# Three equal FFN column chunks, half-height bias matmuls and a rearranged input projection in a fused state-space and FFN kernel

### Which function is being tuned?

```python
h = s4d_kernel(log_dt, x, B, inv_A_real, A_imag, 1024)          # (64, 128, 1024)
h = concatenate([broadcast(cls_tok), h], axis=1)                # (64, 129, 1024)
h = h + attn(layernorm(h))
h = h + ffn(layernorm(h))
# attn(x):
xmid = gelu(x @ w_down.T + b_down)                              # 1024 -> 128
y = hydra(hydra(xmid))
h = xmid + alpha * xmid + (1 - alpha) * y
return x + h @ w_up.T + b_up                                    # 128 -> 1024
# hydra(u): z | xBC | dt2 = u @ in_w.T  (256 | 256 + 16 + 16 | 4 + 4)
#   xBC = silu(causal_conv(xBC, 7 taps) + conv_b); dt = softplus(dt2 + dt_bias)
#   y = ssm_scan forward + ssm_scan backward + xs * (xs @ fcD_w.T + D)
#   return rmsnorm(y * silu(z)) * norm_w @ out_w.T              # 256 -> 128
# ffn(x):
base_out = x @ base_W.T + base_b                                # 1024 -> 1024
probs = softmax(x @ router_W.T + router_b)                      # 15 logits
w = weight of each of 8 experts, from the top 8 probs
lora = ((x @ A.T) * w) @ B.T * 2.0                              # 1024 -> 8*16 -> 1024
return base_out + lora
```

### What was edited?

The 1168 output columns of the FFN (1024 base, 128 LoRA, 15 router and 1 of padding) are cut 392, 392 and 384 instead of 512, 512 and 144; the last 240 base columns share the bank of the LoRA and router columns. `add_base` takes those 240 columns out into `HB` once `route` is done, and their LoRA part follows in a third `lora` and `final`. Bias matmuls use 64 of the 128 rows, two of them on different halves into different banks. `up` writes two banks (`bT`, `bK`). The B and C projection is two matmuls with 64 output partitions, one for each layer's stream, side by side in the partitions 0 to 63 and 64 to 127; the buffers of its convolution hold 128 partitions of 128 elements instead of 48 of 256. The step-size columns go with the z projection, which writes 264 columns for each layer over a bank border. The lists of stages of all engines have a new order, shown in full for TensorE and in part for VectorE.

```diff
-    BCP = 48
-    BIAS_ROWS, BIAS_LO = 64, 32
+    C1, C2 = 392, 784
+    HC = HID - C2
+    BCP = 64
+    LOW, HIGH = slice(0, 64), slice(64, P)
...
-        wbc = sb("wbc", [P, BCP + 2 * NH])
-        wz = sb("wz", [P, DIN])
+        wbc = sb("wbc", [P, BCP])
+        wz = sb("wz", [P, DIN + 2 * NH])
...
-        banks = [keep.enter_context(nc.psum_tensor(f"bank{i}", [P, 512], F32)) for i in range(8)]
+        banks = [keep.enter_context(nc.psum_tensor(f"bank{i}", [P, 512], F32)) for i in range(5)]
+        bXYZ = keep.enter_context(nc.psum_tensor("bXYZ", [P, 1536], F32))
+        banks += [bXYZ[:, 512 * k:512 * (k + 1)] for k in range(3)]
...
-        CB = sb("CB", [BCP, 4, CS])
+        CB = sb("CB", [P, 2, CS])
...
-        CR = sb("CR", [BCP, 4, CS])
-        CM = sb("CM", [BCP, 3, 4, CS])
+        CR = sb("CR", [P, 2, CS])
+        CM = sb("CM", [P, 3, 2, CS])
...
-        bO = banks[0:2]
+        bO = banks[0:3]
         bR = banks[2]
+        SPLIT = (0, C1, C2, HID)
+        RH, RL = HC, HC + P
+        HT = slice(HC + FW - HID, HC + FW - HID + P)
         bK = banks[3]
         bT = banks[4]
         bX, bY, bZ = banks[5], banks[6], banks[7]
-        FC0 = 4 * CS + 16
+        FC0 = 2 * CS
+        ZW, Z0 = DIN + 2 * NH, 512 - CS * 4 - 2 * NH
+        zd = bXYZ[:, 512 + Z0:512 + Z0 + 2 * ZW].rearrange("p (a k) -> p a k", k=ZW)
...
                     def silu_z():
                         if H:
-                            wait(act, q, pin=3)
+                            wait(act, q, pin=3, dtc=1)
                             wait(act, r, yz=1)
-                            inc(act.activation(SZ[:, :], bZ[:, :], ACT.Silu), "sz")
...
                             wait(dve, td, up=h + 1, fetched=2)
                             wait_stored(dve, td - 2, p)
                             c = slice(HALF * h, HALF * (h + 1))
-                            inc(TT(HB[:, p, c], bT[:, :], T2[:, c], ALU.add), "h1")
...
                     def final(h):
                         if E:
                             wait(dve, te, o=h + 1)
-                            c = slice(HALF * h, HALF * (h + 1))
-                            inc(TT(HB[:, 1 - p, c], bO[h][:, :], HB[:, 1 - p, c], ALU.add), "fin")
-                    kernel_p()
+                            if h == 2:
+                                wait(dve, te, fin=1)
+                            c = slice(SPLIT[h], SPLIT[h + 1])
+                            inc(TT(HB[:, 1 - p, c], bO[h][:, 0:SPLIT[h + 1] - SPLIT[h]], HB[:, 1 - p, c], ALU.add), "fin")
+                    def add_base():
+                        if E:
+                            wait(dve, te, rt=1)
+                            inc(TT(HB[:, 1 - p, C2:HID], bR[:, 0:HC], HB[:, 1 - p, C2:HID], ALU.add), "fin")
                     gram(0)
                     gram(1)
-                    kernel_sum()
+                    kernel_p()
+                    skip_scale()
                     gram_forth()
                     gram_sum()
+                    kernel_sum()
                     mix_matrix()
                     shift_real()
-                    skip_scale()
...
                     decays_forth(0)
-                    decays_forth(1)
-                    split_lo(0)
                     final(0)
                     final(1)
+                    split_lo(0)
+                    decays_forth(1)
+                    final(2)
                     split_lo(1)
...
-                    def ffn(c0, c1, bank, ks, last=None):
+                    def ffn(c0, c1, bank, ks):
                         for k in ks:
                             for n, (xs_, ws) in enumerate(((XHI, w_hi), (XHI, w_lo), (XLO, w_hi))):
                                 ins = mm(bank[:, 0:c1 - c0], xs_[:, 1 - p, k, :], ws[:, k, c0:c1],
-                                         start=(c0 == HID and k == 0 and n == 0), stop=(last == k and n == 2))
+                                         start=(c0 == C2 and k == 0 and n == 0), stop=(c0 == C2 and k == KC - 1 and n == 2))
                         return ins
                     def route(a, b):
                         if E:
                             if a == 0:
                                 wait(pe, te, xlo=2)
-                                wait(pe, te - 1, hwl=1)
-                            ins = ffn(HID, FW, bR, range(a, b), last=KC - 1)
+                                wait(pe, te - 1, hwl=1, fin=4)
+                            ins = ffn(C2, FW, bR, range(a, b))
+                            if a == 0:
+                                mm(bR[:, 0:HC], row_sel[LOW, :], base_bias[LOW, C2:HID], start=False, stop=False)
                             if b == KC:
                                 inc(ins, "rt")
+                    def bias_base():
+                        if E:
+                            wait(pe, te - 1, fin=3)
+                            for h, half in enumerate((LOW, HIGH)):
+                                mm(bO[h][:, 0:C1], row_sel[half, :], base_bias[half, C1 * h:C1 * (h + 1)], start=True, stop=False)
                     def bases(h, a, b):
                         if E:
                             if a == 0:
                                 wait(pe, te, xlo=2)
-                                wait(pe, te - 1, fin=h + 1)
-                                mm(bO[h][:, :], row_sel[:, :], base_bias[:, HALF * h:HALF * (h + 1)], start=True, stop=False)
-                            ffn(HALF * h, HALF * (h + 1), bO[h], range(a, b))
+                            ffn(C1 * h, C1 * (h + 1), bO[h], range(a, b))
                     def turn_h():
                         if E:
-                            wait(pe, te, hw=1)
-                            inc(tr(bR[:, 256:256 + P], HW[:, :], ident[:, :]), "trh")
+                            wait(pe, te, hw=1, fin=1)
+                            inc(tr(bR[:, HT], HW[:, :], ident[:, :]), "trh")
                     def lora(h):
                         if E:
                             wait(pe, te, hwl=1)
-                            c = slice(HALF * h, HALF * (h + 1))
-                            mm(bO[h][:, :], HWS[:, 0, :], lb_hi[:, c], start=False, stop=False)
-                            mm(bO[h][:, :], HWS[:, 1, :], lb_hi[:, c], start=False, stop=False)
-                            inc(mm(bO[h][:, :], HWS[:, 0, :], lb_lo[:, c], start=False, stop=True), "o")
+                            c = slice(SPLIT[h], SPLIT[h + 1])
+                            o = bO[h][:, 0:SPLIT[h + 1] - SPLIT[h]]
+                            mm(o, HWS[:, 0, :], lb_hi[:, c], start=(h == 2), stop=False)
+                            mm(o, HWS[:, 1, :], lb_hi[:, c], start=False, stop=False)
+                            inc(mm(o, HWS[:, 0, :], lb_lo[:, c], start=False, stop=True), "o")
                     def up(h):
                         if D:
-                            if h == 0:
-                                wait(pe, td, gtl=1)
-                                bT_free(UP)
+                            wait(pe, td, gtl=1)
+                            c, bU = slice(HALF * h, HALF * (h + 1)), (bT, bK)[h]
+                            mm(bU[:, :], GTS[:, 0, :], wu_hi[:, c], start=False, stop=False)
+                            mm(bU[:, :], GTS[:, 1, :], wu_hi[:, c], start=False, stop=False)
+                            inc(mm(bU[:, :], GTS[:, 0, :], wu_lo[:, c], start=False, stop=True), "up")
+                    def bias_up():
+                        if D:
+                            bT_free(UP)
+                            if A:
+                                wait(pe, i, hev=4)
                             else:
-                                wait(pe, td, h1=1)
-                            c = slice(HALF * h, HALF * (h + 1))
-                            mm(bT[:, :], row_sel[:, :], up_bias[:, c], start=True, stop=False)
-                            mm(bT[:, :], GTS[:, 0, :], wu_hi[:, c], start=False, stop=False)
-                            mm(bT[:, :], GTS[:, 1, :], wu_hi[:, c], start=False, stop=False)
-                            inc(mm(bT[:, :], GTS[:, 0, :], wu_lo[:, c], start=False, stop=True), "up")
+                                wait(pe, min(i - 1, CLS), gelu=1)
+                            wait(pe, td - 1, h1=2)
+                            for h, half in enumerate((LOW, HIGH)):
+                                mm((bT, bK)[h][:, :], row_sel[half, :], up_bias[half, HALF * h:HALF * (h + 1)],
+                                   start=True, stop=False)
...
-                                mm(bY[:, 256 + 8 * a:264 + 8 * a], U[:, 1 - p, a, :], wbc[:, BCP:BCP + 2 * NH],
-                                   start=True, stop=True)
-                            inc(mm(bY[0:BCP, 0:256], wbc[:, 0:BCP], u, start=True, stop=True), "pin")
+                                ins = mm(bY[BCP * a:BCP * (a + 1), 0:2 * CS], wbc[:, :], U[:, 1 - p, a, :], start=True, stop=True)
+                            inc(ins, "pin")
...
                     def project_z():
```

(109 more changed lines are left out.)

89 lines of the change are left out of this document (45 added, 44 removed).

### What does the profiler show before the change?

How to read it: one execution, slowest core, us unless ns; L and a number is a source line. 1 busy time by engine, 2 the same in 40 slices (tenths; PEclk the granted TensorE clock), 3 DMA queues, 4 the chain that set the end, 5 groups by cost and what they waited for, 6 DMA issues and landing times.

```text
span 2315.8 us, 51899 instructions
## 1 busy us (share of the span) xinstructions
PE 2160.1 (93%) x14117; PEld 1805.7 (78%) x14117; DVE 1843.7 (80%) x4980; ACT 1527.5 (66%) x2921; POOL 1095.6 (47%) x1350
## 2 busy tenths in 40 slices
PE   2366999999999999999999999999999999999997
PEld 2245888888888888888888888888888888888776
DVE  8666788888888888888888888888888888887763
ACT  4465676667766677666777667676676766767552
POOL 5543554445544455444554445544455444554321
PEclk8577999999999999999999999999999999999999
DMA  5201111222112221122221222212222112221111
GB/s 150 65 26 36 56 51 47 64 64 64 50 46 64 64 64 58 37 64 64 64 61 35 64 64 64 63 34 61 64 64 64 35 60 64 64 64 38 62 40 34
DMA packets 90061, 132.61 MB, mean 57 GB/s; under 512 B 20379, under 2 KB 63559, under 8 KB 90006
## 3 DMA queue, kind: packets, MB, share of 16 engines
q1 hardware_dynamic: 87496, 126.12, 18.4%
q10 hardware_dynamic: 2510, 5.83, 0.8%
HBM read 55.17 MB, written 76.74 MB: 57 GB/s over the span
## 4 chain that ended last, share of the span: by engine, by line
issue 44%; PE 27%; POOL 9%; DVE 7%; ACT 6%; POOLq 1%; DVEq 0%; ACTq 0%
PE bank L1644 5%; PE bank L1545 5%; POOL CB L934 4%; PE bank L1600 3%; PE bank L1575 2%; DVE NF L1274 2%; ACT L1039 2%; POOL XD L885 2%; PE bank L1718 2%; PE bank L1702 2%; POOL RS L919 1%; PE bank L1577 1%; PE bank L1576 1%; POOL RS L898 1%; PE bank L1692 1%
## 5 line engine op out<-in xcount | busy, mean ns | idle before, releaser
L1545 PE MATMUL bank<-w_hi,XHI 128*128 128x512 f32 (+1 forms) x1560 | 623.0, 399 | 0.0
L1545 PE MATMUL bank<-w_lo,XHI 128*128 128x512 f32 (+1 forms) x1560 | 555.1, 356 | 0.0
L1545 PE MATMUL bank<-w_hi,XLO 128*128 128x512 f32 (+1 forms) x1560 | 554.6, 355 | 0.0
L1180 DVE SCALAR_TENSOR_TENSOR CX<-bank,cw,CX 128x252 f32<-128x252 f32 (+5 forms) x804 | 335.6, 459 | 62.2 <-ACT CX L977 62.0
L934 POOL TENSOR_TENSOR CB<-CB,CM 48x252 f32<-48x252 f32 (+5 forms) x402 | 293.1, 729 | 153.5 <-ACT CM L962 142.6
L1545 PEld LDWEIGHTS bank<-w_hi,XLO 128*128 128x128 f32 x1560 | 295.5, 189 | 46.9
L1545 PEld LDWEIGHTS bank<-w_lo,XHI 128*128 128x128 f32 x1560 | 297.0, 190 | 41.2
L1545 PEld LDWEIGHTS bank<-w_hi,XHI 128*128 128x128 f32 x1560 | 296.7, 190 | 41.2
L962 ACT ACTIVATE T<-bank 64x512 f32<-64x512 f32 x256 | 151.4, 591 | 261.9 <-PE bank L1634 257.2
L898 POOL TENSOR_TENSOR RS<-VE,half_neg 128x1 f32<-128x1 f32 x65 | 35.5, 546 | 370.7 <-DVE VE L1372 370.7
L925 POOL TENSOR_TENSOR RB<-m_gt,AS 128x512 fp32r<-128x512 f32 x134 | 165.0, 1231 | 56.9 <-DVE AS L1446 56.9
(11 more groups left out here) (295 smaller groups left out, 5375.1 us busy)
## 6 DMA issues: line engine op xcount, KB each, us to landing
carried<-T SPq DMA_DIRECT2D x65, 512.0 KB, 4.7
T<-carried SPq DMA_DIRECT2D x65, 512.0 KB, 3.8
out<-HB SPq DMA_DIRECT2D x129, 256.0 KB, 3.2
tables<-tab SPq DMA_DIRECT2D x8, 560.0 KB, 4.1
TB<-tables SPq DMA_DIRECT2D x64, 70.0 KB, 2.7
carried<-U SPq DMA_DIRECT2D x65, 64.0 KB, 3.5
XM<-carried SPq DMA_DIRECT2D x65, 64.0 KB, 4.7
XI<-in_x SPq DMA_DIRECT2D x128, 32.0 KB, 2.7
```

What stands on the lines that cost most here:

```text
L1180: inc(STT(CX[:, c, :, s:CS], src[:, :, 0:CS - s], cw[:, c, k:k + 1], CX[:, c, :, s:CS], ALU.mult, ALU.add), "conv")
L1545: ins = mm(bank[:, 0:c1 - c0], xs_[:, 1 - p, k, :], ws[:, k, c0:c1], start=(c0 == HID and k == 0 and n == 0), stop=(last == k and n == 2))
```

### What were the times without the change?

| what | value |
| --- | --- |
| time, median of 3 | 2320.03 us (2318.91 to 2320.72) |
| span of the profiled execution | 2315.8 us |
| TensorE (PE) busy | 2160.1 us, 93% of the span |
| VectorE (DVE) busy | 1843.7 us, 80% |
| ScalarE (ACT) busy | 1527.5 us, 66% |
| GpSimd (POOL) busy | 1095.6 us, 47% |
| mean DMA rate | 57 GB/s |

### What was expected?

The prediction took TensorE as the bound; its list was to lose about 1.9 us an iteration, of which 1.5 us x 65 = 98 us would remain after waits, giving 2220 us, range 2180 to 2270 us.

### Faster or slower?

New time over old: 0.9712, so faster.

The kernel after takes 2251.61 us (median of 4 runs, 2249.73 to 2254.79) against 2319.47 us of the kernel before on the same chip: the ratio is 0.9712, 95% interval 0.9699 to 0.9726, so 67.9 us less. The forecast was 2220 us, range 2180 to 2270. The span of the profiled execution is 2253.1 us.

What follows compares the result with a forecast made beforehand.

Steps and rivals of the forecast that it cites:

- The columns: FFN matmuls on TensorE: a slice as nine matmuls, 1.65 us instead of 1.73 us, 0.7 us less in an iteration.
- What bounds the kernel: Steady part: TensorE bounds it, busy 31.77 of 32.01 us, so work taken off shortens each iteration unless waits grow.
- The bias pairs: Bias matmuls on TensorE: overlapping pairs on two halves, plus a short one for the last columns, save 0.5 us.
- The projections: Step-size and B/C projections: without four short matmuls and with two overlapping B/C matmuls, some 0.7 us of 1.10 go.
- The third LoRA part: TensorE's list: the added LoRA piece costs 0.1 us.
- The waits: Mixing matmul: with less TensorE work ahead of it, a wait of about 0.4 us for VectorE's matrix.
- The order: Risk: VectorE's new order and added pieces make TensorE wait over 2 us more an iteration, about 2335 us; slower 0.05.
- additions to the output: VectorE: the fourth piece of the output brings some 0.6 us more work.

### Why the prediction held, and which of its steps failed

The main cause of the 67.9 us is that the FFN's 1168 columns go in equal chunks, in an order of stages that lets TensorE use it. 48 matmuls of 0.233 us and 24 of 0.112 us became 48 of 0.178 us and 24 of 0.174 us: 1.14 us less in each of 65 iterations. With the old columns put back into the kernel after, in its own order, it took 2319.58 us, 68 us more, the whole gain. With the equal columns alone put into the kernel before, in the old order (and the last 240 base columns left out of the output), it took 2324.76 us, no gain. By the starts of the matmuls, what the projections add is about what the biases cost; the projections were not tried alone in the new order.

The time came into the forecast range partly by luck. The columns gave 0.4 us an iteration more than forecast and the waits did not grow, where 0.4 us had been set down for them; the biases came out 1.1 us an iteration worse. Besides, the forecast's own terms, 0.7 + 0.5 + 0.7 - 0.1 us, add up to 1.8 and not to the 1.9 us that it went on with; less the wait they give 1.4 us an iteration, 2229 us.

- **What bounds the kernel.** The prediction had TensorE as the bound, 31.77 us busy of 32.01. That was right for the kernel after (31.06 of 31.19 us), but it left out how near VectorE's chain was. The kernel before, with the columns alone, turned all of the freed time into waits of TensorE: the step into the LoRA matmuls grew by 0.59 us, that into the router's turn by 0.31, and those into the step sizes and around the second up projection by 0.16 each, 1.2 us in all. A busy share of 83% in VectorE did not show this; it is in the order.
- **The columns.** The prediction took 0.183 us a matmul, and 0.7 us from it. Measured are 0.178 us for 392 columns, 0.174 us for 384, and 1.14 us in an iteration; 5 to 9 ns on each of 72 matmuls are the 0.45 us that it missed. The mechanism, a floor of 0.11 us under the short matmuls, was right; the size was too small by 0.4 us of 1.14. The Trainium skill ("TensorEngine Tiling (Array Packing)", section "Instruction Overhead") puts such a floor at some 60 cycles for a matmul; the trace shows it higher here, 0.112 us from start to start for 144 fp32r columns, and 0.113 us for the 256 columns of the decay sums.
- **The bias pairs: the step that failed.** The prediction had the pairs on the two halves overlap and, with a short one for the last columns, save 0.5 us. They do overlap, 3 ns apart, but TensorE pays on the way to 64 rows and back. A lone half-height matmul costs 0.35 to 0.40 us more than a full-height one: 0.09 us ahead of it, 0.19 us in its own step and 0.1 us behind. With all five at full height the kernel took 2212.32 us, 39.3 us less than with the pairs; with the four biases of the kernel before cut to 64 rows it took 2411.86 us, 95 us more. The term was 0.5 us of gain and is 0.6 us of loss beside full height: 0.38 us for the lone 240-column bias, 0.17 us for the pair of 392 columns, and nothing for the pair of 512 columns, whose overlap just pays for the trip. The Trainium skill says in the same page, section "Key Properties", that a change of tiling mode drains TensorE, and the traces agree: by that rule the pairs would have had to save more than a drain on either side, and they saved 0.18 and 0.23 us of columns. The trace of the kernel before showed that there is a price, at the 64-row mixing matmuls: 0.09 us more on the way in (a step of 0.20 us where 0.11 would do). In the kernel after, where an FFN matmul follows them, the way out shows too (0.28 instead of 0.17 us). The prediction did not look there; the trip of a lone bias matmul then cost nearly twice these 0.2 us.
- **The projections.** Forecast 0.7 us. Worked out from the starts of the matmuls, with the seam to the fp32r matmuls behind them, step sizes, B/C and z took 0.53 + 0.56 + 0.11 + 0.86 = 2.06 us before (step sizes, B/C, seam, z with its seam) and take 1.08 + 0.37 + 0.11 = 1.56 us after (z, B/C, seam), 0.5 us less. Put alone into the kernel before they made it slower, 2334.98 us, as their time also went into waits. The third LoRA part, forecast at 0.1 us, cost nothing: six matmuls of 0.233 us became six of 0.178 and three of 0.11 us, 1.40 us both times.
- **The waits.** The prediction put a new wait of 0.4 us at the mixing matmul. It did not come: the step into it takes 0.27 us in the kernel after and 0.20 us before, and that is the same 0.09 us above a plain matmul in both, the way into a 64-row tile. The prediction read the matrix as finished just ahead of its use; it was there 0.8 us ahead, and in the kernel after 1.25 us, as VectorE finishes it earlier in the new order. A wait of 0.29 us, and 0.1 us of start-up behind it, came at `project_out`: six FFN matmuls hide ScalarE's copy of `YT` in both kernels, and they now last 1.06 instead of 1.40 us, while the copy runs to 1008.94 us and `project_out` starts at 1008.99. So a new wait of 0.4 us was right in size, by luck, and at the wrong place; and the prediction did not have it that two waits of the kernel before would go, 0.25 us at the LoRA matmuls and 0.26 us at the step sizes. In all the waits changed by some 0.1 us.
- **The order.** The prediction treated the new order only as a risk. It is a condition: the same work in the old order, with the new stages beside their nearest old ones, took 2383.84 us, 132 us more than in the new one, with 1.8 us of waits an iteration. VectorE did get 0.5 us of additions to the output more, as forecast (0.6 us), but its busy time fell.

In sum -1.14 for the columns, -0.5 for the projections, +0.57 for the biases is -1.07 us against -1.00 measured; the forecast was -1.5 us. The bias term is measured against full height in the new kernel, and the seams between fp32 and fp32r matmuls, which moved too, are not in the sum, so the agreement to 0.1 us is not proof of each term. Not settled is which places of the new order matter. New lists on VectorE, ScalarE and GpSimd against TensorE's old one took 2429.76 us, so the lists go together; single moves were not tried.

### What carries over to other kernels?

Where one engine is busy to 99%, ask which chain comes second before pricing the work taken off it: the time that equal columns free on TensorE was worth 68 us in one order of stages and nothing in another. Cut a row of matmuls into chunks of equal width so that none falls under the floor. Do not send TensorE to a smaller tile and back for one short matmul or a pair; a full-height matmul with zero rows was 0.35 us cheaper than one of half height. Two full-height ones in a row beat an overlapping pair by 0.17 us at 392 columns and equalled it at 512. Had the half-height biases been left out of the change, it would have taken 2212 us and not 2252 us.

### What did the runs show of the hardware that was not expected?

Three of VectorE's operations with both inputs in SBUF ran faster in the new order. Groups of VectorE by form, window 500 to 2000 us, of the kernel before:

```profile
L1434 DVE TENSOR_TENSOR RF<-m_lt,AS 128x512 fp32r<-128x512 f32 x92 | 98.0, 1104 | 0.0
L1280 DVE TENSOR_TENSOR NF<-NF,NB 128x512 f32<-128x512 f32 x47 | 56.7, 1206 | 1.6
L1226 DVE TENSOR_TENSOR VB<-TB 128x512 f32<-128x512 f32 x47 | 42.8, 910 | 0.0
```

and the same three of the kernel after:

```profile
L1444 DVE TENSOR_TENSOR RF<-m_lt,AS 128x512 fp32r<-128x512 f32 x96 | 66.1, 689 | 0.0
L1290 DVE TENSOR_TENSOR NF<-NF,NB 128x512 f32<-128x512 f32 x49 | 33.9, 692 | 1.7
L1236 DVE TENSOR_TENSOR VB<-TB 128x512 f32<-128x512 f32 x48 | 32.7, 682 | 0.0
```

Before, they take 1.10, 1.21 and 0.91 us instead of 0.69 (two of RF, one of each other in an iteration); after, 2 x 0.42 + 0.51 + 0.23 = 1.6 us of VectorE's time in an iteration are gone. The added pieces of the output cost 0.5 us, and its busy time fell by 1.55 us all the same. GpSimd pays a part: its 1024-column T<-T went from 1195 to 1716 ns. The Trainium skill ("SBUF — State Buffer", section "SBUF: two separate sides") says that VectorE and GpSimd share one pair of ports as an exclusive lock, which an operation of VectorE with two SBUF inputs also takes, and that the one that starts first keeps it for its whole instruction while the other waits. The traces agree for NF and VB: in the kernel before an operation of GpSimd was under way when they began, and ran beside them for 0.66 and 0.36 us; in the kernel after VB begins ahead of GpSimd's NB, runs beside it for 0.52 us and is not slowed. They do not settle it for RF, which has GpSimd's operations beside it for most of its time in both kernels, and they do not show that one always waits for the other's whole instruction. In the same work in the old order, RF took 1106 ns and NF 1205 ns again, but in the run with the new lists on three engines NF was down to 692 ns and the kernel still slow, so this goes with the new order's gain and is not shown to be its cause.
